# Bias columns and weights in another feature order, one list of positions for layer 0, one list of steps for layer 1

**Profile.** One profiled execution on the slowest core, in us unless ns is written; L12 is line 12 of the kernel. 1 busy time (PEld: TensorE's weight loads), 2 busy tenths in 40 slices (PEclk: granted clock), 3 DMA queues, 4 the chain that ended last, 5 costly groups with the idle time before them and its releaser, 6 DMA issues. The chain is left out here.

```text
span 1077.6 us, 20865 instructions
## 1 busy us (share of the span) xinstructions
PE 949.0 (88%) x7827; PEld 646.6 (60%) x7882; DVE 761.3 (71%) x2139; ACT 470.8 (44%) x829; POOL 45.8 (4%) x60
## 2 busy tenths in 40 slices
PE   4489999999999998779898989898989885899996
PEld 2345555565555654347585757574757575788885
DVE  5687878888787869675666666668788764566653
ACT  2057676666657666445252525251525111223231
POOL 8000101010000000000000000000000000000000
PEclk9899999999999999899999999998999886899999
DMA  5452314122222300000000000000000000000000
GB/s 138 95 128 47 68 40 64 43 51 62 47 50 44 72 9 2 3 3 1 1 1 2 2 2 1 2 3 2 1 2 2 2 1 1 1 21 11 21 11 20
DMA packets 34933, 28.86 MB, mean 27 GB/s; under 512 B 5264, under 2 KB 33648, under 8 KB 34832
## 3 DMA queue, kind: packets, MB, share of 16 engines
q1 hardware_dynamic: 34832, 27.52, 11.7%
HBM read 18.10 MB, written 8.45 MB: 25 GB/s over the span
## 5 line engine op out<-in xcount | busy, mean ns | idle before, releaser
L670 DVE TENSOR_REDUCE l_mx<-ps 128x1 f32<-128x512 f32 (+3 forms) x352 | 213.9, 636 | 59.4 <-PE ps L459 57.8
L558 ACT ACTIVATE l_PT<-ps 128x512 f32<-128x512 f32 x320 | 185.1, 596 | 107.0 <-PE ps L483 105.8
L455 PE MATMUL ps<-l_kS,l_qS 128*128 128x256 bf16 (+3 forms) x489 | 119.0, 302 | 8.8 <-DVE l_mx L670 8.6
L479 PE MATMUL ps<-l_qS,l_kS 128*128 128x128 bf16 (+3 forms) x480 | 109.3, 294 | 1.3 <-DMA l_qS<-l_mT 1.3
L459 PE MATMUL ps<-maskb,identb 128*128 128x128 bf16 (+2 forms) x352 | 86.6, 246 | 10.3 <-DMA l_kS<-by_feature 8.1
L455 PEld LDWEIGHTS ps<-l_kS,l_qS 128*128 128x128 bf16 x512 | 45.9, 98 | 79.8 <-DVE l_mx L670 44.8
L497 PE MATMUL ps<-l_PT,l_va 128*32 128x512 f32 (+3 forms) x1024 | 88.7, 442 | 0.2 <-ACT l_PT L558 0.2
L483 PE MATMUL ps<-maskb,identb 128*128 128x256 bf16 (+1 forms) x320 | 80.5, 251 | 2.9 <-DMA l_qS<-l_mT 1.0
L1172 PEld LDWEIGHTS ps<-l_lv,l_PT 128*128 128x128 f32 x512 | 64.1, 200 | 20.5 <-issue 15.1
L1172 PE MATMUL ps<-l_lv,l_PT 128*128 128x65 f32 x512 | 65.4, 283 | 5.7 <-issue 3.7
L1279 ACT ACTIVATE l_PT<-ps 128x1024 f32<-128x1024 f32 x32 | 32.7, 1023 | 75.3 <-PE ps L1163 75.3
(11 more groups left out here) (296 smaller groups left out, 1833.5 us busy)
## 6 DMA issues: line engine op xcount, KB each, us to landing
by_feature<-l_part SPq DMA_DIRECT2D x16, 384.0 KB, 2.5
l_qS<-by_feature SPq DMA_DIRECT2D x96, 64.0 KB
l_kS<-by_feature SPq DMA_DIRECT2D x96, 64.0 KB
out_dram<-xs SPq DMA_DIRECT2D x8, 256.0 KB, 2.3
xs<-in_L_attn_x_dram SPq DMA_DIRECT2D x2, 256.0 KB, 2.8
l_PT<-in_L_ffn_wkv_heavy_dram SPq DMA_DIRECT2D x1, 512.0 KB, 4.5
l_qS<-l_mT SPq DMA_DIRECT2D x32, 12.0 KB
w<-in_L_ffn_W_dram SPq DMA_DIRECT2D x2, 256.0 KB, 3.4
```

What stands on the lines that cost most here:

```text
L455: pe.matmul(ps[:, bank, x * N:(x + 1) * N], lhsT=q[:, h, qt * P:(qt + 1) * P], rhs=k[:, h, 0:N], start=x == 0, stop=False)
L479: pe.matmul(ps[:, bank, c:c + N], lhsT=kS[a][:, h, kt * P:(kt + 1) * P], rhs=qS[a][:, h, kt * P:S], start=c == 0, stop=False)
L558: act.activation(PT[:, n % PT_SLOTS, :], ps[:, BANK_S + (b * N_EXP + n) % SLOTS, :], ACT.Exp).then_inc(exped, 1)
L670: dve.tensor_reduce(mx[:, grp % 2, qt, heads[0]:heads[-1] + 1], ps[:, BANKS_MAX[(b * N_MAX + n) % 3], 0:len(heads) * (qt + 1) * P].rearran ...
```

**Timings so far.**

- time of 3 runs: 1082.75 us median (1081.99 to 1086.28)
- the profiled execution's own time: 1079.15 us
- its span: 1077.6 us, mean granted TensorE clock 0.964
- PE busy: 949.0 us (88%)
- DVE busy: 761.3 us (71%)
- ACT busy: 470.8 us (44%)
- 0 to 43.3 us (up to the first "max" step's work): PE, DVE busy: 16.28, 24.01 us; DMA share 0.53
- 43.3 to 440 us (layer 0): PE, DVE busy: 369.25, 318.55 us; granted clock 0.99
- 440 to 466 us (between the layers): PE, DVE busy: 20.91, 20.25 us; granted clock 0.80
- 466 to 860 us (layer 1's turns): PE, DVE busy: 355.16, 279.43 us; granted clock 0.98
- 860 to 1077.6 us (layer 1's end, heavy): PE, DVE busy: 187.38, 119.11 us; granted clock 0.92

**Reference program.**

```python
xn = layernorm(x)
# layer 0: 16 heads of 8 features, ALiBi with a causal mask, softmax attention, out projection
x = x + L0_attn(xn) + L0_ffn(xn)        # ffn: shared squared-relu expert, plus top-2 of 8 experts with truncated weights
xn = layernorm(x)
# layer 1: Chebyshev-feature linear attention (11 orders, 16 heads of 8), and
#   light local attention in windows of 128 (8 heads of 64) plus
#   heavy attention of 128 routed queries on 256 routed keys (routing: 50 steps of coordinate descent, top-k)
x = x + L1_attn(xn) + L1_ffn(xn)
```

**Patch.** In layer 0 the positions become one table (`AT`, with other entries for batch 0 and for the tail), with other values. Features of query and key are ordered by (feature in head, head) instead of (head, feature in head), by copies of the turned weights and by 8 loads for the bias; so one transfer takes the same rows of one or several parts, and a partition's heads are contiguous in DRAM: 8 transfers for a half of a batch where there were 13. For batch 0 both projections stand together (in two PSUM banks), its layouts go in three pieces of 4, 4 and 8 heads, and the fixed rows of the second buffer are laid later. The copies of the later weights move from VectorE to ScalarE. In layer 1 the turned normalised rows that the routing scores need are kept in a buffer of layer 0's and used again by the projections, so their second normalisation, turn and copy go; the turn is one list of steps, and `turn_out` writes another PSUM bank, so the scores of the next window wait for the exponential alone. The diff's core:

```diff
-Q_PART = (0, 0, 1, 1, 0, 2)
-K_PART = (0, 1, 0, 1, 2, 0)
-ROW_POS = HD0 * len(Q_PART)
+Q_RUNS = ((0, 3), (0, 2), (0, 1))
+K_RUNS = ((0, 2), (0, 2), (0, 1), (2, 1))
+ROW_POS = HD0 * sum(count for _, count in Q_RUNS)
...
-MAX_FROM, MAX_STEP = -18.5, TURN / N_MAX
-PROJECT_AT = (33.8 - 2 * TURN, 45.8 - 2 * TURN)
...
-    yield 36.3 - 2 * TURN, "logits"
-    yield 0.3 - TURN, "hidden"
-    yield 8.5 - TURN, "lay_out", 0
-    yield 20.5 - TURN, "lay_out", 1
-    yield 21.8 - TURN, "v"
...
+SCORE_STEP, MAX_STEP = 1.2, TURN / N_MAX
+FIRST_HEADS = ((0, 4), (4, 8), (8, H0))
+
+AT = {
+    "norm 0": -96.3, "norm 1": -87.1, "norm 2": -84.4, "norm 3": -73.9, "turn": -69.2, "project 0": -62.9,
+    "split 0 0": -60.66, "split 0 1": -58, "project 1": -50.2, "split 1 0": -48.66, "split 1 1": -47.5,
+    "logits": -57.5, "hidden": -47.7, "lay_out 0": -44, "lay_out 1": -26, "v": -26.9, "max": -18.5, "parts": 0.88,
+    "minus_max": 2.92, "scores": 0.38, "weigh": 2.79, "turn_out": 4.71, "out_turn": 59.2, "out_project": 60.2,
+}
+FIRST_AT = {
+    "project 0": -62.2, "split 0 0": -62.1, "project 1": -62, "split 0 1": -61.9, "split 1 0": -61.8, "split 1 1": -61.7,
+    "lay_out 0": None, "lay_out 1": None, "lay_out_first": -39.5, "other_rows": -39.4,
...
+}
...
+        LOADS = 1 + len(Q_RUNS) + len(K_RUNS)
...
-        FIRST_LOADS = 7
+        laid_mid, other_rows_laid = m.sem("laid_mid"), m.sem("other_rows_laid")
+        FIRST_LOADS = 6 + HD0
...
+        def project_bank(b, n):
+            return BANKS_MAX[0] if (b, n) == (0, 1) else BANK_M
...
-                    (g.bqkv[:], w["L0_attn_b_qkv"].rearrange("(c p) -> p c", p=P)),
+                    *((g.bqkv[HD0 * 2 * d:HD0 * 2 * (d + 1), 0:2], w["L0_attn_b_qkv"][0:2 * P].rearrange("(c h d) -> d h c", h=H0, d=HD0)[d])
+                      for d in range(HD0)),
...
-            for a in range(2):
-                sp.wait_ge((rows_clear, later_rows_clear)[a], 2)
+
+            def lay_fixed(a, landed):
                 for rows, r, kind in [(kS[a], ROW_POS, 0), (qS[a], ROW_POS, 1)] + [(kS[a], ROW_MAX + c, 2) for c in range(3)]:
-                    sp.dma_start(rows[r:r + 1, :, :], fixed[:, kind:kind + 1, :].to_broadcast([1, H0, S])).then_inc(rows_laid, 16)
+                    sp.dma_start(rows[r:r + 1, :, :], fixed[:, kind:kind + 1, :].to_broadcast([1, H0, S])).then_inc(landed, 16)
+
+            def lay_heads(a, heads, landed):
+                sp.dma_start(qS[a][ROW_MAX:ROW_MAX + 3, heads, :], none[:].to_broadcast([3, heads.stop - heads.start, S])).then_inc(landed, 16)
+                for rows, side, runs in ((qS[a], 0, Q_RUNS), (kS[a], 1, K_RUNS)):
+                    r = 0
+                    for c, count in runs:
+                        sp.dma_start(rows[HD0 * r:HD0 * (r + count), heads, :],
+                                     by_feature[side, c:c + count].rearrange("c (d h) s -> (c d) h s", d=HD0)[:, heads, :]).then_inc(landed, 16)
+                        r += count
+
+            sp.wait_ge(rows_clear, 2)
+            lay_fixed(0, rows_laid)
...
+                elif name == "lay_out_first":
+                    sp.wait_ge(stored, upto(0, 32, 32))
+                    for (first, end), landed in zip(FIRST_HEADS, (laid, laid_mid, laid_late)):
+                        lay_heads(a, slice(first, end), landed)
+                elif name == "other_rows":
+                    sp.wait_ge(later_rows_clear, 2)
+                    lay_fixed(1, other_rows_laid)
                 elif name == "lay_out":
                     sp.wait_ge(stored, upto(b, 32, 32))
                     sp.sem_inc(held, 1)
                     sp.wait_ge(st_made, upto(b - 2, N_EXP, N_EXP // 2 * (n + 1)) if b >= 2 else 1)
-                    half, landed = slice(n * H0 // 2, (n + 1) * H0 // 2), laid_late if n else laid
-                    sp.dma_start(qS[a][ROW_MAX:ROW_MAX + 3, half, :], none[:].to_broadcast([3, H0 // 2, S])).then_inc(landed, 16)
-                    for rows, side, parts in ((qS[a], 0, Q_PART), (kS[a], 1, K_PART)):
-                        for r, c in enumerate(parts):
-                            sp.dma_start(rows[HD0 * r:HD0 * r + HD0, half, :],
-                                         by_feature[side, c].rearrange("(h d) s -> d h s", d=HD0)[:, half, :]).then_inc(landed, 16)
+                    lay_heads(a, slice(n * H0 // 2, (n + 1) * H0 // 2), laid_late if n else laid)
...
-                        pe.wait_ge(rows_laid, 16 * 10)
+                        if b < 2:
+                            pe.wait_ge((rows_laid, other_rows_laid)[b], 16 * 5)
                         pe.wait_ge(laid, upto(b, 16 * LOADS, 16 * LOADS))
+                    if b == 0 and n == len(MAX_UNITS):
+                        pe.wait_ge(laid_mid, 16 * LOADS)
...
-            act.copy(g.wt[:, 0:3, :], ps[:, 0, 0:3 * P]).then_inc(wqkv_made, 1)
+            for c in range(2):
+                act.copy(g.wt[:, c, :].rearrange("p (d h) -> p h d", h=H0),
+                         ps[:, 0, c * P:(c + 1) * P].rearrange("p (h d) -> p h d", h=H0))
+            act.copy(g.wt[:, 2, :], ps[:, 0, 2 * P:3 * P]).then_inc(wqkv_made, 1)
...
+                elif name == "later_weights":
+                    act.wait_ge(w_turned, 1)
+                    act.copy(g.wt[:, 3, :], ps[:, 0, 3 * P:4 * P]).then_inc(moved, 1)
+                    act.copy(g.wt[:, 4:7, :], ps[:, 1, 0:3 * P]).then_inc(moved, 1)
+                    act.copy(g.wout4[:], ps[:, 4, :].rearrange("p (r d) -> p r d", r=4)).then_inc(moved, 1)
+                    for c in (0, 1):
+                        heads = ps[:, 2 + c, :].rearrange("p (h k d) -> p h k d", h=4, k=2)
+                        for k, dst in ((0, g.wkh), (1, g.wvh)):
+                            act.copy(dst[:, c * 256:c * 256 + 256].rearrange("p (h d) -> p h d", h=4),
+                                     heads[:, :, k, :]).then_inc(moved, 1)
...
-                    dve.wait_ge(w_turned, 1)
-                    dve.tensor_copy(g.wt[:, 3, :], ps[:, 0, 3 * P:4 * P]).then_inc(moved, 1)
-                    dve.tensor_copy(g.wt[:, 4:7, :], ps[:, 1, 0:3 * P]).then_inc(moved, 1)
-                    dve.tensor_copy(g.wout4[:], ps[:, 4, :].rearrange("p (r d) -> p r d", r=4)).then_inc(moved, 1)
-                    for c in (0, 1):
-                        heads = ps[:, 2 + c, :].rearrange("p (h k d) -> p h k d", h=4, k=2)
-                        for k, dst in ((0, g.wkh), (1, g.wvh)):
-                            dve.tensor_copy(dst[:, c * 256:c * 256 + 256].rearrange("p (h d) -> p h d", h=4),
-                                            heads[:, :, k, :]).then_inc(moved, 1)
+                elif name == "later_factors":
...
-FRONT = ([("turn_xn", 0), ("turn_xr", 0), ("cheb_k", 0), ("cheb_q", 0), ("cheb_v", 0)]
-         + [("local_q", c) for c in range(4)] + [("local_k", 0), ("local_k", 1)] + [("sum_keys", t) for t in range(T)]
-         + [("kv", 0), ("local_k", 2), ("kv", 1), ("local_k", 3), ("kv", 2)] + [("local_v", c) for c in range(3)] + [("cheb_out", n) for n in range(3)] + [("local_v", 3)]
-         + [("cheb_project", r) for r in range(4)])
-COST = {"sum_keys": 0.75, "cheb_project": 0.5, "kv": 0}
-
-GAPS = {"scores": 4, "turned_scores": 3, "weigh": 2, "turn_out": 2, "project_out": 0.4}
-BESIDE = {(0, "turned_scores"): [("keys", 0)], (0, "weigh"): [("keys", 1)], (0, "turn_out"): [("keys", 2), ("queries", 0)],
-          (1, "scores"): [("keys", 3), ("queries", 1)], (1, "turned_scores"): [("keys", 4), ("queries", 2)],
-          (1, "weigh"): [("queries", 3)], (1, "turn_out"): [("queries", 4)],
-          (3, "scores"): [("norm", 0)], (3, "turn_out"): [("norm", 1)]}
+TURN_ORDER = [(name, int(n)) for name, n in (step.split(".") for step in """
+    scores.0 cheb_v.0 cheb_k.0 cheb_q.0 turn_xr.0 keys.0 turned_scores.0 queries.0 keys.1 local_k.0 local_q.0 keys.2
+    keys.3 local_q.1 weigh.0 scores.1 turn_out.0 local_q.2 queries.1 local_q.3 keys.4 turned_scores.1 queries.2
+    project_out.0 local_k.1 queries.3 sum_keys.0 weigh.1 scores.2 sum_keys.1 turn_out.1 sum_keys.2 sum_keys.3 queries.4
+    project_out.1 turned_scores.2 kv.0 local_v.0 kv.1 local_v.1 weigh.2 scores.3 local_v.2 local_k.2 turn_out.2 kv.2
+    local_k.3 turned_scores.3 project_out.2 cheb_out.0 cheb_out.1 cheb_out.2 weigh.3 keep.0 norm.0 cheb_project.0
+    cheb_project.1 cheb_project.2 local_v.3 turn_out.3 cheb_project.3 project_out.3
+""".split())]
+OF_WINDOWS = ("scores", "turned_scores", "weigh", "turn_out", "project_out")
+FRONT = [step for step in TURN_ORDER if step[0] not in OF_WINDOWS + ("norm", "keep", "keys", "queries")]
+CUTS_END = ("cheb_out", 0)
...
-        xnT_all = [tq[:, 1 + b, :] for b in range(B)]
+        xnT_all = [g.xnT_all[:, b * T * (D + 1):b * T * (D + 1) + S] for b in range(B)]
...
-            return 6 if i == B - 1 else 0
+            return 6 if i == B - 1 else 2
...
-                    if name == "turn_xn":
-                        pe.wait_ge(xn_made, upto(b, 1, 1))
```

(119 more changed lines are left out.)

**Effect.** The edit saved 2.6% of the run time.

| | before | after |
|---|---|---|
| median of 4 runs | 1083.41 us (1081.99 to 1086.28) | 1056.71 us (1048.7 to 1062.69) |
| ratio, 95% interval | | 0.9736 [0.9698, 0.9774] |
| span of the profiled execution | 1077.6 us | 1054.7 us |
| PE, DVE, ACT busy | 949.0, 761.3, 470.8 us | 945.7, 755.2, 472.2 us |

The time lies in the range that was forecast, near the predicted 1061 us. How it comes about is not what was forecast. Three lines of the timeline of the kernel after (at 36.14, 452.22 and 890.77 us) cut its execution into four stages; the others answer to the lines of the start and of the rows' second turn in the earlier trace rows. Columns: start in us, duration, engine, line, operation, count, and in brackets the idle time before.

The account below looks back on a forecast made before the run. TensorE was taken to bound the kernel, busy 949 of 1077.6 us. Gains of 7 + 3 + 4.6 + 7 + 1, about 22 us, gave 1061 us, between 1046 and 1076 us.

Parts of the forecast that it names:

- The start, 7 us: Kernel start: store leaves some 2 us earlier, 8 longer transfers precede the first maxima, which begin at about 36 us; 7 us won.
- The first layer's batches, 1 us won: Layer 0's later batches: TensorE busy 93% of the time, shorter transfers off the path, new positions worth 1 us.
- 3 us between the layers: Before layer 1's first projections: TensorE's 2.75 us wait for rows normalised again goes, with its turn; 3 us won.
- 4.6 us in the turns: Layer 1's seven turns: the second turn of the rows goes, saving 4.6 us of TensorE.
- The waits of layer 1, a third to a half of two waits, 7 us: Layer 1's turns: new order and free banks take a third to half of 12.7 and 5.4 us waits; 7 us.
- the way to a slower time: Layer 1's seven turns: TensorE waits for VectorE's new place, 5 us a turn; about 1095 us; slower given 0.05.

**Why the prediction was right in the sum and wrong in its parts.**

The main cause of the measured gain is the second layer's new order of steps, which needs the free PSUM bank. With all the rest of the change in place, the old order of steps took 1095.57 us and the new one 1056.71 us; from the second layer's first turn of rows to the heavy part's first gather that is 480.6 against 438.6 us, where the free bank alone gave 1.5 us. A new wait of 22.9 us in the first layer's batches, which the prediction had not seen, made these 17.3 us longer and took part of the gain back. With the one position that makes that wait put back, the kernel took 1025.51 us, ratio 0.9435 to the kernel before.

- *The start, 7 us: right, in size and in mechanism.* It was said that the store leaves 2 us earlier, that few longer transfers then stand before the first maxima, and that the copies of the later weights come last, so that the maxima begin at about 36 us. The store left at 22.45 instead of 25.24 us, the first maxima ran at 36.14 instead of 43.36 us, and what they waited for last was a copy of those weights on ScalarE (2.34 us of idling).
- *The first layer's batches, 1 us won: wrong in sign; this is the step that failed.* It was said that shorter transfers are off the path there and that new positions are worth 1 us. The batches took 416.1 instead of 398.8 us. One new position put the first half of the next batch's layout, eight transfers, ahead of the 12 KB transfer of the second group's minus-maxima (which TensorE needs for the transposed scores) on the one queue that both use; TensorE waited for it in seven batches, 22.9 us in all. With that position back the waits were 0.4 us and the batches took 388.5 us. In the kernel before, the same move alone made 63.8 us of such waits and took the kernel to 1156.8 us. So it is the place that makes the wait, whether the list ahead is long or short.
- *The rows normalised and turned a second time: 3 us between the layers, right; 4.6 us in the turns, not there by themselves.* It was said that these rows are already there before the first projections, and that each turn saves the matmuls of a turn. From the first turn of rows to the first projection the time fell from 19.1 to 15.9 us, and TensorE's last wait before it from 2.75 to 0.67 us; with the work dropped and the old plan kept it fell by 1.5 us, so the rest is the new order's. In the turns, dropping the work while the old plan of steps and the old bank stayed won nothing: layer 1 took 482.1 us, where it took 477.5 us with the work still in. TensorE's wait for the Chebyshev copies fell from 5.4 to 0.7 us between 490 and 860 us, but its wait for the exponential rose from 1.1 to 10.1 us, and the old plan, with one step fewer to spread, had put less work ahead of it. Over all of layer 1 its idle time rose from 60.9 to 64.1 us, and its busy time did not fall (416.6 and 418.0 us, at a granted clock of 0.95 and 0.94).
- *The waits of layer 1, a third to a half of two waits, 7 us: right mechanism, far too small.* Only the waits for the scaled output and for the Chebyshev copies were counted, 18.1 us together, and a third to a half of them was to go. Nearly all went: between 480 and 850 us 1.5 us was left. All idle time of TensorE from the first query projection of the Chebyshev features to the last (six turns and the rest of batch 0's front) was 34.9 us (357.5 us less 322.6 us busy), and after the change 16.2 us. The wait for VectorE's new place in the list, priced at 5 us a turn as the way to a slower time, did not come: in that stretch the largest row of waits for VectorE is 2.6 us in all. A part of the gain is busy time: with the bank free in both, the same 2754 matmuls were busy for 323.7 us in the old order and 309.5 us in the new one, with a granted clock of 0.97 against 0.99 in the mean; by stretches of 60.2 us the old order shows 1.00, 1.00, 0.97, 0.91, 0.94 and 0.97, and by stretches of 54.3 us the new one 1.00 in all but one (0.97). How the 14.2 us split between clock and overlap was not separated.
- *The sum, 22 us (the terms add up to 22.6):* in the profiled execution the start gave 7.2, layer 1 37.5, and the batches of layer 0 took 17.3 us. The heavy part, whose code the change does not touch, was 4.6 us longer, at a granted clock of 0.93 where it was 0.97. That the predicted time held is luck: a gain in layer 1 that was sized at 14.6 us and came to 37.5 met a loss in layer 0 that was not seen at all.

What stays open: with the layout's position back, the batches of layer 0 are 10 us shorter than before the change. Between 70 and 440 us TensorE's wait for the row maxima is no longer listed and that for the parts of the maxima is 0.6 us (before 6.7 and 3.7 us), so something else in the first layer's part helps; what, was not tried. TensorE's busy time in these batches can't be compared with the kernel before, nor can the busy share of 93% that the forecast read there be taken as exact: of its 3316 matmuls there 55 have no record in that trace.

**What to carry to other kernels.**

A table of positions for transfers that leave one after another on one queue has to be read as a whole: before a bulk transfer is moved up, look for the small transfers that now stand behind it, and for who waits on them; here 4.5 units of position cost 27.6 us in the first layer's batches, and TensorE's busy share over the whole kernel, 88% before and 90% after, did not show it. Where an engine waits for others in each turn, count all its idle time and not only the longest two rows, since a better order of the same instructions can win the idle time and, by a steadier clock, some busy time too. And dropping work from an engine that waits in the same turn may win nothing there: where the work stood between another engine's start and its result, the wait for that result takes its place.

**What the runs showed of the hardware.**

The heavy part's code is the same in all seven kernels, and it took 159.4, 159.2 and 158.1 us in three executions and 163.9 to 164.1 us in the four others. The difference sits at the end, where the granted clock falls or doesn't. From the first gather to the start of the last 32 matmuls of "weigh" the kernel before took 145.96 us and the kernel after 145.97 us. Those 32 matmuls took 3.68 to 4.52 us in the first three executions and 6.92 to 6.93 us in the four others. Windows of the kernel after, cut by the same work (from the last but one `project_out` to these matmuls, and from there to the end):

```profile
1026.23:1036.74 10.51, 7.49 (x51) 6.12 (x51) 7.38 (x10) 1.29 (x2) 0.00 (x0) 0.94 0.08 25
1036.74:1054.70 17.96, 12.17 (x53) 11.02 (x52) 2.46 (x10) 1.88 (x3) 0.00 (x0) 0.50 0.05 15
```

and of the kernel before:

```profile
1053.50:1064.19 10.69, 7.67 (x52) 6.30 (x52) 7.38 (x10) 1.29 (x2) 0.00 (x0) 0.92 0.09 25
1064.19:1077.60 13.41, 7.47 (x53) 6.74 (x52) 2.47 (x10) 1.88 (x3) 0.00 (x0) 0.88 0.07 20
```

TensorE did the same work with the same two pauses (1.7 and 1.3 us) in the first window of each, and yet the clock then stood at 1.2 GHz to the end in one execution and was mostly at 2.4 GHz in the other. That is worth 4.6 us here in either direction, for no reason in the code that the traces show, and a comparison of single executions has to allow for it.
